# Gated cross-attention and mixture of experts: x columns by DMA, both batches' probabilities through DRAM, down-projections ten steps behind

**Profiler page.** How to read it: one execution, slowest core, us unless ns; L and a number is a source line. 1 busy time by engine, 2 the same in 40 slices (tenths; PEclk the granted TensorE clock), 3 DMA queues, 4 the chain that set the end, 5 groups by cost and what they waited for, 6 DMA issues and landing times.

```text
span 97.8 us, 1450 instructions
## 1 busy us (share of the span) xinstructions
PE 89.1 (91%) x421; PEld 71.0 (73%) x421; DVE 65.9 (67%) x184; ACT 60.6 (62%) x131; POOL 64.0 (65%) x68
## 2 busy tenths in 40 slices
PE   4999797995999899999999999999999999999760
PEld 3788465975887568888888788888888888885540
DVE  3485889299999955584798565967754966578020
ACT  3238891977684999381656375577994865787020
POOL 6656443968542999997555555579697557469800
PEclk9999999999999999999999999999999999999999
DMA  2989950000000000000000004990000020000003
GB/s 43 341 243 373 420 219 8 0 7 0 0 0 0 3 0 0 0 0 0 0 7 0 0 10 142 348 369 2 0 0 7 0 107 0 0 0 3 0 0 107
DMA packets 2472, 6.75 MB, mean 69 GB/s; under 512 B 280, under 2 KB 920, under 8 KB 2464
## 3 DMA queue, kind: packets, MB, share of 16 engines
q1 hardware_dynamic: 2176, 6.37, 18.1%
q10 hardware_dynamic: 288, 0.28, 0.9%
HBM read 6.11 MB, written 0.54 MB: 68 GB/s over the span
## 4 chain that ended last, share of the span: by engine, by line
PE 72%; DVE 13%; POOL 6%; issue 4%; ACT 2%; DVEq 0%
PE H1a L683 10%; PE H2a L683 9%; PE H1b L683 8%; PE H2b L683 8%; PE Ya L713 4%; PE Yb L713 4%; PE Ya L717 4%; PE Ya L715 4%; DVE glu L517 4%; PE Yb L717 4%; PE Yb L715 4%; POOL hid_lo L249 3%; PE Ya L640 3%; POOL rstd L238 2%; DVE x L448 2%
## 5 line engine op out<-in xcount | busy, mean ns | idle before, releaser
L249 POOL TENSOR_TENSOR hid_lo<-hid,hid_hi 128x512 fp32r<-128x512 f32 x31 | 40.2, 1310 | 15.7 <-ACT hid_hi L364 15.6
L364 ACT ACTIVATE hid_hi<-hid 128x512 fp32r<-128x512 f32 x32 | 19.6, 623 | 1.1 <-DVE hid L527 1.1
L243 POOL TENSOR_TENSOR w_lo<-w_raw,w_hi 128x384 fp32r<-128x384 f32 x16 | 16.0, 1012 | 5.3 <-ACT w_hi L290 4.5
L517 DVE TENSOR_TENSOR glu<-silu,H2a 128x512 f32<-128x512 f32 x16 | 11.0, 686 | 10.8 <-ACT silu L358 10.6
L358 ACT ACTIVATE silu<-H1a 128x512 f32<-128x512 f32 x16 | 9.5, 595 | 10.9 <-PE H1a L683 10.8
L517 DVE TENSOR_TENSOR glu<-silu,H2b 128x512 f32<-128x512 f32 x15 | 10.3, 685 | 6.5 <-ACT silu L358 6.5
L358 ACT ACTIVATE silu<-H1b 128x512 f32<-128x512 f32 x15 | 8.9, 597 | 9.1 <-PE H1b L683 9.1
L527 DVE TENSOR_TENSOR hid<-glu,PBa 128x512 f32<-128x512 f32 x16 | 10.8, 682 | 0.0
L527 DVE TENSOR_TENSOR hid<-glu,PBb 128x512 f32<-128x512 f32 x16 | 10.6, 680 | 0.0
L238 POOL TENSOR_TENSOR rstd<-var_eps,minus_half 128x4 f32<-128x4 f32 (+1 forms) x5 | 4.5, 895 | 6.1 <-DVE var_eps L429 6.1
L290 ACT ACTIVATE w_hi<-w_raw 128x384 fp32r<-128x384 f32 x16 | 7.9, 514 | 0.0
(11 more groups left out here) (183 smaller groups left out, 203.9 us busy)
## 6 DMA issues: line engine op xcount, KB each, us to landing
w_raw<-weights SPq DMA_DIRECT2D x3, 768.0 KB, 8.3
spread<-scratch SPq DMA_DIRECT2D x4, 512.0 KB, 5.2
w_raw<-weights SPq DMA_DIRECT2D x2, 384.0 KB, 4.8
x_in<-x SPq DMA_DIRECT2D x2, 256.0 KB, 3.5
out<-x_n SPq DMA_DIRECT2D x1, 256.0 KB, 2.0
out<-x_n SPq DMA_DIRECT2D x2, 128.0 KB, 1.8
par_a<-params_a ACTq DMA_DIRECT2D x1, 142.0 KB, 3.3
par_b<-params_b ACTq DMA_DIRECT2D x1, 133.0 KB, 3.4
```

The lines of the kernel that those rows point to most:

```text
L243: pool.tensor_tensor(out=w_lo[:, h], in0=w_raw[:, h], in1=w_hi[:, h], op=ALU.subtract).then_inc(s_wlo, 1)
L249: pool.tensor_tensor(out=hid_lo[:, s % RING], in0=hid[:, s % SHORT], in1=hid_hi[:, s % RING], op=ALU.subtract).then_inc(s_hlo, 1)
L364: act.activation(hid_hi[:, s % RING], hid[:, s % SHORT], ACT.Copy).then_inc(s_hhi, 1)
L517: dve.tensor_tensor(glu[:, s % RING], silu[:, s % SHORT], H2[bank_of(s)][:], ALU.mult).then_inc(s_glu, 1)
```

**Timings so far.**

- time, median of 3 runs: 99.14 us (99.13 to 99.15)
- the profiled execution: 99.61 us, its span 97.8 us
- PE busy: 89.1 us (91%)
- VectorE, ScalarE, GpSimd busy: 65.9, 60.6, 64.0 us
- chain that ended last, by engine: PE 72%, DVE 13%, POOL 6%, issue 4%, ACT 2%
- DMA: 6.75 MB

**Reference program.**

```python
# x (2, 512, 128), ctx (2, 77, 128), w12 (8, 512, 128), w3 (8, 128, 256)
q = layernorm(x) @ Wq + bq;  k = ctx @ Wk + bk;  v = ctx @ Wv + bv
attn = softmax(q @ k.T * 128 ** -0.5)
x = x + tanh(g_xattn) * (attn @ v)
n = layernorm(x)
scores = n @ gate_w.T                                   # (.., 8)
top, idx = top_k(scores, 2)
total_probs = sum(one_hot(idx, 8) * softmax(top)[..., None])
h12 = einsum('btd,ehd->bteh', n, w12)
hidden = silu(h12[..., :256]) * h12[..., 256:]
y = sum_e(total_probs[..., e] * (hidden[e] @ w3[e].T))
return x + tanh(g_ffn) * y
```

**Modification.**

- x is handed in a second time in columns (`x_columns`, 512 KB in all) and lands by DMA in `x_col`; TensorE's transposes of x and ScalarE's copies of them go. The first transfers stand in another order, the first weights come in smaller pieces, and four passes stand where six kept TensorE going at the start.
- Both batches' probabilities go through the DRAM scratch and are copied into PSUM by ScalarE (`bring`), so `spread` by matmul goes, with its constants and the pair of high and low probabilities. The two probabilities per token are worked out by ScalarE; some small tiles lie in PSUM.
- The down-projection stands 10 steps behind in the first batch and 11 in the second; `glu` has ten buffers instead of eight. The first `hid` comes at step 8.
- The down-projections of the second batch are done by halves of the tokens in two banks; of the last four steps the first half comes ahead of the second.
- In the attention ScalarE does four exponentials, then the copies of their columns; the second batch's columns are copied at step 0 instead of step 1, and the first batch's result at step 26 instead of 24 (its transposes at 26 instead of 25).

The core of the diff:

```diff
-PIECES = (2, 2, 4, 4, 4)
+PIECES = (1, 1, 2, 4, 4, 4)
...
 RING = 8
+GLU_RING = 10
 SHORT = 4
-DOWN_LAG = 8
-LAST = (STEPS - 1) % RING
+DOWN_LAG = (10, 11)
+SPLIT = 4
...
 def hid_done(s):
 
-    if s < 5:
+    if s < 8:
         return 0
-    if s <= 18:
-        return s - 4
-    late = {19: 16, 20: 17, 21: 18, 22: 20, 23: 21}
-    return late.get(s, min(s - 2, STEPS) if s < STEPS else STEPS)
-
-
-def spread_step(g):
-
-    late = {0: 5, 1: 5, 8: 20, 9: 22, 10: 23, 11: 24, 12: 26, 13: 28, 14: 30, 15: 31}
-    return late.get(g, 2 * g + 4)
+    first = {8: 1, 9: 2, 10: 3, 11: 5, 12: 6, 13: 7, 14: 9, 15: 10, 16: 11, 17: 13, 18: 14, 19: 16, 20: 17, 21: 18,
+             22: 20, 23: 21}
+    return first.get(s, s - 2 if s < 27 else s - 1)
+
+
+BRING_STEP = (8, 10, 11, 12, 13, 15, 16, 18, 20, 22, 23, 24, 26, 28, 30, 31)
...
-        glu = sb("glu", [P, RING, TOK])
+        glu = sb("glu", [P, GLU_RING, TOK])
+        prob_row = sb("prob_row", [E, B, TOK])
+        spread = sb("spread", [P, E, TOK])
...
-        ps_fin = [Y[0], H1[0], H2[0]]
+        ps_fin = [Y[0], H1[1], H2[1]]
...
+            sp.dma_start(par_q[:], params_q).then_inc(s_par_q, 16)
             sp.dma_start(x_in[:, 0], x_rows[0]).then_inc(s_x[0], 16)
-            sp.dma_start(par_q[:], params_q).then_inc(s_par_q, 16)
+            sp.dma_start(w_raw[:, 0:1], weights[:, 0:1]).then_inc(s_w[0], 16)
             sp.dma_start(x_in[:, 1], x_rows[1]).then_inc(s_x[1], 16)
             for q, n in enumerate(PIECES):
-                if q == 1:
+                if q == 2:
                     sp.wait_ge(s_par_b, 16)
                 h = sum(PIECES[:q])
-                sp.dma_start(w_raw[:, h:h + n], weights[:, h:h + n]).then_inc(s_w[q], 16)
-            sp.wait_ge(s_pc, 2)
-            sp.dma_start(scratch, prob_row[:]).then_inc(s_scratch, 16)
-            sp.wait_ge(s_scratch, 16)
-            for q in range(E // 2):
-                sp.dma_start(spread_1[:, 2 * q:2 * q + 2],
-                             scratch[2 * q:2 * q + 2].unsqueeze(0).broadcast_to([P, 2, TOK])).then_inc(s_spread[q], 16)
+                if q:
+                    sp.dma_start(w_raw[:, h:h + n], weights[:, h:h + n]).then_inc(s_w[q], 16)
+            for b in range(B):
+                sp.wait_ge(s_pc, b + 1)
+                sp.dma_start(scratch[b], prob_row[:, b]).then_inc(s_scratch, 16)
+                sp.wait_ge(s_scratch, 16 * (b + 1))
+                for q in range(E // 2):
+                    if b:
+                        sp.wait_ge(s_pb, 2 * q + 2)
+                    sp.dma_start(spread[:, 2 * q:2 * q + 2],
+                                 scratch[b, 2 * q:2 * q + 2].unsqueeze(0).broadcast_to([P, 2, TOK])).then_inc(s_spread[q], 16)
...
-            for h in range(2, 11):
+            for h in range(2, 12):
                 w_low(h)
             power(4, 3, slice(0, T))
-            w_low(11)
...
             act.dma_start(par_a[:], params_a).then_inc(s_par_a, 16)
+            act.dma_start(x_col[:, 0], x_columns[:, 0]).then_inc(s_xc[0], 16)
             act.dma_start(par_b[:], params_b).then_inc(s_par_b, 16)
+            act.dma_start(x_col[:, 1], x_columns[:, 1]).then_inc(s_xc[1], 16)
...
             def gap(b):
                 act.wait_ge(s_diff, b + 1)
-                act.activation(half_tanh[:, b], diff[:, b], ACT.Tanh, scale=0.5).then_inc(s_gap, 1)
+                act.activation(half_tanh[:, b], diff[:, b], ACT.Tanh, scale=-0.5).then_inc(s_gap, 1)
+                act.wait_ge(s_gp, 4)
+                act.wait_ge(s_gap, b + 1)
+                for r in range(2):
+                    act.activation(p12[:, b, :, r], half_tanh[:, b], ACT.Identity, bias=half_gate[:, 0:1],
+                                   scale=half_gate[:, 1 - r:2 - r]).then_inc(s_p12, 1)
 
             def prob_columns(b):
                 act.wait_ge(s_pt, b + 1)
-                if b == 0:
-                    act.activation(prob_col[:], ps_prob[b][:], ACT.Copy).then_inc(s_pc, 1)
+                act.activation(prob_row[:, b], ps_prob[b][0:E], ACT.Copy).then_inc(s_pc, 1)
+
+            def bring(g):
+                b, e = divmod(g, E)
+                act.wait_ge(s_spread[e // 2], 16 * (b + 1))
+                if g < 2:
+                    act.wait_ge(s_glu, 3)
                 else:
-                    act.activation(prob_row[:], ps_prob[b][0:E], ACT.Copy).then_inc(s_pc, 1)
-
-            def bring(g):
-                e = g - E
-                act.wait_ge(s_spread[e // 2], 16)
-                act.wait_ge(s_hid, 2 * g - 2)
-                act.activation(PB[g % 2][:], spread_1[:, e], ACT.Copy).then_inc(s_pb1, 1)
+                    act.wait_ge(s_hid, 2 * g - 2)
+                act.activation(PB[g % 2][:], spread[:, e], ACT.Copy).then_inc(s_pb, 1)
...
             w_high(0)
+            w_high(1)
             exps(0, 0, 1)
             exps(0, 1, 2)
             exps(0, 2, 3)
+            exps(0, 3, 4)
             exp_columns(0, 0, HALF_COLS[0])
-            exps(0, 3, 4)
-            w_high(1)
             exp_columns(0, 1, HALF_COLS[1])
...
             for s in range(STEPS):
                 silu_step(s)
-                for g in range(E, HALVES):
-                    if spread_step(g) == s:
+                for g in range(HALVES):
+                    if BRING_STEP[g] == s:
                         bring(g)
                 if s == 0:
+                    exp_columns(1, 2, slice(0, TOK))
                     gap(0)
                 if 6 + s < HALVES:
                     w_high(6 + s)
-                if s == 1:
-                    exp_columns(1, 2, slice(0, TOK))
-                if s == 4:
+                if s == 3:
                     prob_columns(0)
...
-                if s == 24:
+                if s == 26:
                     act.wait_ge(s_y, HALVES)
                     act.activation(y_col[:, 0], Y[0][:], ACT.Copy).then_inc(s_yc, 1)
...
             for half, cols in enumerate(HALF_COLS):
-                if half == 0:
-                    act.wait_ge(s_y, STEPS + 1)
-                act.activation(y_col[:, 1, cols], Y[1][:, cols], ACT.Copy).then_inc(s_yc, 1)
+                act.wait_ge(s_y, STEPS - SPLIT + 1 + half)
+                act.activation(y_col[:, 1, cols], Y[1 - half][:, cols], ACT.Copy).then_inc(s_yc, 1)
...
-                dve.tensor_tensor(diff[:, b], best[:, b, :, 1], best[:, b, :, 0], ALU.subtract).then_inc(s_diff, 1)
+                dve.tensor_reduce(diff[:, b], best[b][:, :, 0:2], AX.X, ALU.subtract).then_inc(s_diff, 1)
...
             def probabilities(b):
-                dve.wait_ge(s_gap, b + 1)
-                dve.wait_ge(s_gp, 4)
-                for r in range(2):
-                    note(dve.scalar_tensor_tensor(out=p12[:, b, :, r], in0=half_tanh[:, b],
-                                                  scalar=half_gate[:, 1 - r:2 - r],
-                                                  in1=half_gate[:, 0:1].broadcast_to([P, T]), op0=ALU.mult, op1=ALU.add))
+                dve.wait_ge(s_p12, 2 * b + 2)
                 all_noted()
-                chain(dve.tensor_tensor(pr[:, b], hot[:, b], p12[:, b].unsqueeze(3).broadcast_to([P, T, 2, E]), ALU.mult))
-                if b == 0:
-                    note(dve.tensor_tensor(prob_pair[:, :, 0:E], pr[:, b, :, 0], pr[:, b, :, 1], ALU.add))
-                    note(dve.tensor_tensor(prob[:, b], pr[:, b, :, 0], pr[:, b, :, 1], ALU.add))
-                    all_noted()
-                    dve.tensor_tensor(prob_pair[:, :, E:2 * E], prob[:, b], prob_pair[:, :, 0:E].bitcast(F32),
-                                      ALU.subtract).then_inc(s_pp, 1)
-                else:
-                    dve.tensor_tensor(prob[:, b], pr[:, b, :, 0], pr[:, b, :, 1], ALU.add).then_inc(s_pp, 1)
+                chain(dve.tensor_tensor(pr[b], hot[b], p12[:, b].unsqueeze(3).broadcast_to([P, T, 2, E]), ALU.mult))
+                both = pr[b].rearrange("p i r e -> p i e r")
+                dve.tensor_reduce(prob[:, b], both, AX.X, ALU.add).then_inc(s_pp, 1)
...
                 dve.wait_ge(s_h2, s + 1)
-                if s >= RING:
-                    dve.wait_ge(s_hid, s - RING + 1)
-                dve.tensor_tensor(glu[:, s % RING], silu[:, s % SHORT], H2[bank_of(s)][:], ALU.mult).then_inc(s_glu, 1)
+                if s >= GLU_RING:
+                    dve.wait_ge(s_hid, s - GLU_RING + 1)
+                dve.tensor_tensor(glu[:, s % GLU_RING], silu[:, s % SHORT], H2[bank_of(s)][:], ALU.mult).then_inc(s_glu, 1)
...
             def hidden_step(s):
                 dve.wait_ge(s_glu, s + 1)
-                if s < HALVES:
-                    dve.wait_ge(s_pb, s // 2 + 1)
-                else:
-                    dve.wait_ge(s_pb1, s // 2 + 1 - E)
+                dve.wait_ge(s_pb, s // 2 + 1)
...
-            dve.wait_ge(s_x[0], 16)
-            for i in range(T):
-                part_stats(0, i, x_in[:, 0, i])
             dve.wait_ge(s_par_q, 16)
             chain(dve.reduce_sum(wq_sum[:], par_q[:], AX.X))
```

(119 more changed lines are left out.)

21 lines of the change are left out of this document (2 added, 19 removed).

**Predicted.** TensorE was taken to bound the kernel wherever the change acts, apart from the start. Five gains (1.0, 0.9, 1.9, 1.8, 0.4) sum to 6.0 us, two waits return 2.8: 99.14 - 6.0 + 2.8 = 95.9 us, range 93.6 to 97.9.

**Effect.** New time over old: 1.0203, so slower.

The changed kernel took 101.42 us (median of 4 runs) beside 99.15 us for the kernel before on the same chip: a ratio of 1.0203, with a 95% interval of 1.0165 to 1.0242. It is slower by 2.3 us, where a gain of 3.2 us was forecast. Its executions differ among themselves, from 101.06 to 103.14 us, where those of before stay within 99.13 to 99.63; the trace is of the slowest, and beside it stands a second trace of the same kernel, of an execution of 100.57 us.

What follows compares the result with a forecast made beforehand.

Steps and rivals of the forecast that it cites:

- the first term of the sum: At the start, x's transposes (0.85 and 1.04 us) leave the chain before the scores; 1.0 of 1.9 us counted as gain.
- The second batch's exponential columns a step earlier: TensorE's 1.07 us wait for these columns mostly goes, as ScalarE copies them a step earlier: 0.9 us gained.
- No spreads by TensorE: TensorE's eight spreads of probabilities, 0.23 us each, become copies by ScalarE: 1.9 us gained.
- one eviction less: In the last four steps, halving into two banks hides one eviction of 0.39 us: 0.4 us gained.
- No standing still behind a low part at the end: Eleven queued steps instead of eight give TensorE work during GpSimd's 1.74 us low part: 1.8 us gained.
- Waits at step 26: No down-projection stands between ScalarE's copy of the first batch's result and the transposes needing it: 1.4 us lost.
- Waits in steps 8 to 14: Around these steps ScalarE and GpSimd have more to do than TensorE: an estimated 1.4 us of waits lost.
- The rival that the prediction named: DRAM round trip lands some 5 us later, hidden steps shift, TensorE stands at step 10: 100.5 us; slower given 0.04.

**Why the prediction was wrong.**

The prediction was 95.9 us (93.6 to 97.9) and the kernel took 101.4. The 5.5 us between them lie in two places: 3.3 in the start, where a gain of 1.0 was forecast and 2.3 were lost, and 2.2 in the rest, where a gain of 2.2 was forecast and nothing came.

**The main cause of the outcome is the start**: what comes ahead of the feed-forward steps, x in columns by DMA, the order of the first transfers and fewer passes (matmuls on zeros, which only keep TensorE going). With the start of the change alone on the kernel before, the kernel took 102.77 us beside 99.23, a ratio of 1.0376 (1.0272 to 1.0479); with all of the change but its start it took 99.17 beside 99.23, a ratio of 0.999 (0.9965 to 1.0016). In the traces everything from step 2 (the first whole up-projection) to the end takes 77.4 us before, and 77.4 in two executions of the changed kernel, of 103.14 and 100.57 us. One thing limits this: three of the eleven executions with all but the start took 102.1 to 102.2 us at a mean granted clock of 0.966, and none of the kernel before did.

**The step that failed is the first term of the sum**, which took 1.0 of the transposes' 1.9 us as a gain, "the statistics of the second batch's x still precede the first scores on VectorE, and x now shares the queues with its own columns". The transposes of x did leave the chain, and the right hindrance was named, but it was sized as a smaller gain and is a loss. 512 KB of columns and a piece of weights came ahead of, or beside, the second batch's x: its statistics started at 7.35 and 8.15 us in two traces against 5.64, and the first scores were taken 0.24 and 1.04 us later than before, not 1 us earlier. The Trainium skill, DMA: Bandwidth & Descriptors, section "Issuing engines are not separate DMA queues", says that transfers issued from SyncE and ScalarE share the same 16 DMA engines and interleave. The trace agrees: in two runs that asked for the second batch's rows ahead of the weights, at the same 1.6 us as before, they still landed at 6.2 and 6.5 us instead of 5.6, beside the columns that ScalarE issues on a queue of its own. With the weights ahead they landed at 7.3 and 8.1 us.

**What the prediction did not see at all: TensorE's clock.** The transposes were counted only as 0.85 and 1.04 us of work. They also kept TensorE busy, with the six passes, from 1.44 us until the scores; two passes fewer and no transposes left it with 0.48 us of waiting for the keys after 2.8 us of work. Which of these holds the level back was not taken apart. From the first scores to step 2 the kernel before takes 20.36 - 8.55 = 11.81 us; the changed one takes 12.59 us when the high level comes at 17 us and 14.40 us when it comes at 21.6. A run of the changed kernel with more passes and the second batch's x asked for earlier, whose level is high from about 7 us on, takes 20.26 - 8.37 = 11.89 us. So, against that run, the low level costs 0.7 and 2.5 us, more than the late data in either trace. In the execution of 100.57 us the chain that ended last lies on TensorE alone from 4.58 to 16.43 us, with no transfer in it. Of the 2.6 us between the two executions, 1.8 come after the first scores, with the level, and 0.8 before them, with x.

Passes alone did not mend it. With eight instead of four the level stayed low until about 18 us in one trace; with the second batch's x asked for earlier besides, it rose at 7 us in another and was lost again from 17 to 24 us. With ten, two of them in the wait for the keys, it rose at 5 us, but after a wait of 1.30 us for the late x it was low from 12 to 22 us (granted clock 0.50). With TensorE kept going through the whole start, and x as late as in the change, the level stayed high from 7 us on and the kernel took 100.69 us, a ratio of 1.0188 (1.0131 to 1.0244); six of those passes stood in the way of other work, so this is not the late data's price alone. With ten passes at the start, ten instead of six ahead of the normalised rows, and the second batch's x asked for ahead of the weights, the first scores stood at 8.37 us, step 2 at 20.26, and the kernel took 99.78 us, a ratio of 1.0084 (1.0046 to 1.0121). The Trainium skill, TensorE: Matmul & The Clock Gate, section "What's actually happening", says that the array runs at 1.2 GHz until it has been busy for a while, falls back after idling, and that the point of the change differs from run to run, since the monitor is not started with the kernel. The traces agree that it differs, and by more than the half microsecond that the Trainium skill gives there: two executions of one kernel rose at about 17 and at 21.6 us, although in both TensorE had been at work from 1.44 us on, with a single wait of 0.48 us before 10 us.

**The rest was forecast as a gain of 2.2 us and gave none.** Point by point, by TensorE's timelines (the execution of 100.57 us against the kernel before):

- The second batch's exponential columns a step earlier: forecast 0.9, and from step 2 to step 3 the kernel takes 2.28 instead of 3.63 us, 1.35 less. Right, and a little more.
- No spreads by TensorE, 1.9, and one eviction less, 0.4: both came. From the end of the last down-projections to the end of the span it takes 3.5 instead of 4.0 us.
- No standing still behind a low part at the end: forecast 1.8. No wait stands in the last down-projections any more, but there was less to gain. The prediction took the whole low part of 1.74 us as a wait; during it the kernel before does one more down-projection (the first and the last of its matmuls, then the first of the next down-projection; start and length in us):

```profile
89.76 0.50 PE L713 MATMUL Yb<-hid_hi,w_hi 128*128 128x512 f32 x1
...
90.32 0.40 PE L717 MATMUL Yb<-hid_hi,w_lo 128*128 128x512 f32 x1
91.45 0.50 PE L713 MATMUL Yb<-hid_hi,w_hi 128*128 128x512 f32 x1 [0.73 <-POOL hid_lo L249]
```

Its last nine down-projections take about 1.4 us longer than at 0.69 us each, so the term was too large by 0.4 us.
- Waits at step 26: forecast 1.4. The trace has 1.51 us, for the copy that is the fourth piece of ScalarE's work there. Right.
- Waits in steps 8 to 14: forecast 1.4. From step 3 to step 14 TensorE has two down-projections less (1.4 us) and five spreads less (1.2), and the stretch still takes 23.72 instead of 23.60 us: 2.7 us of new waits, 1.65 of them at the first down-projection, which was expected at about 34.4 us and came at 38.37. This term was mis-sized by 1.3 us. The round trip through DRAM was not what ended last there. ScalarE's rows of the changed kernel (100.57 us) from step 8 on, start and length in us:

```profile
33.25 0.60 ACT L350 ACTIVATE silu<-H1b 128x512 f32<-128x512 f32 x1 [0.59 <-PE H1b L648]
33.74 0.60 ACT L318 ACTIVATE PBa<-spread 128x512 f32<-128x512 f32 x1
...
34.68 0.87 ACT L375 ACTIVATE x_n<-x,shift_n,rstd 128x128 f32<-128x128 f32 x2
35.45 0.58 ACT L350 ACTIVATE silu<-H1a 128x512 f32<-128x512 f32 x1
35.93 0.52 ACT L283 ACTIVATE w_hi<-w_raw 128x384 fp32r<-128x384 f32 x1
36.34 0.62 ACT L356 ACTIVATE hid_hi<-hid 128x512 fp32r<-128x512 f32 x1
```

ScalarE takes up the spread probabilities right behind the silu of step 8, with no wait for the transfer, and the first hidden part, ready at 35.3 us (34.63 + 0.68), is split only at 36.34, behind normalised rows, the silu of step 9 and a weight's high part. GpSimd's low part follows from 37.05 to 38.32, and the first down-projection starts at 38.37 after waiting 1.65 us. Whether an earlier place for the split would give the microsecond back was not tried.
- Not counted: the down-projections of the second batch in two halves are six matmuls of 0.12 us instead of three of 0.23, about 0.4 us over 16 steps. Another 0.5 us closes the balance; it lies in small pieces and was not taken apart.

So 1.35 + 1.9 + 1.4 + 0.45 = 5.1 us were gained after step 2, and 2.7 + 1.5 + 0.4 + 0.5 = 5.1 us given back. The rival that the prediction named, a late round trip through DRAM, did not come about: the kernel is slower for another reason.

**What to carry to other kernels.**

Work on TensorE that a change takes out of the start may have been keeping its clock up: count what it leaves as waits, and look at the durations of equal matmuls afterwards, before the chain of waits. A tensor that is loaded a second time in another layout can push back the loads that the first result waits for; put these first in the order of issue (between two kernels that differ in nothing else, the first scores came at 9.57 and 8.53 us). And where a change removes work from the bounding engine, follow the in-order list of the engine that takes it over: its turn, not the transfer, may decide when the result comes.

**What was not expected of the hardware.**

- The level of TensorE's clock, once up, was lost after waits of about a microsecond (1.30, 0.91 and 0.77 us of idling in three traces) and stayed low for 6 to 10 us although TensorE was busy for most of it. What precisely loses or restores it stays open; the kernel before has waits of 0.47 and 0.56 us in the same stretch and keeps it.
- The same first work, eight passes and a wait of 0.48 us, was followed by the high level at 7 us in one trace and at about 18 us in another.
- The clock column shows a loss (0.50), but not that the level has never been up: it reads 1.00 over passes that take 0.43 us for 512 columns. At the start of a kernel only the durations tell.
- 512 KB of columns, and 192 KB of weights asked for earlier, moved the landing of the second batch's x (256 KB) by 1.7 and 2.5 us in two traces, and a load of 133 KB that ScalarE issues behind the first columns now takes 5.4 us from issue to landing instead of 3.4.
